# Row tiles for the second pass over the attention scores, three head pairs in turn, with the last pairs moved to the next turn of the loop

**Trace summary.** One profiled execution on the slowest core, in us unless ns is written; L12 is line 12 of the kernel. 1 busy time (PEld: TensorE's weight loads), 2 busy tenths in 40 slices (PEclk: granted clock), 3 DMA queues, 4 the chain that ended last, 5 costly groups with the idle time before them and its releaser, 6 DMA issues.

```text
span 499.2 us, 9385 instructions
## 1 busy us (share of the span) xinstructions
PE 408.2 (82%) x2138; PEld 325.9 (65%) x2139; DVE 250.1 (50%) x678; ACT 193.7 (39%) x355; POOL 197.4 (40%) x281
## 2 busy tenths in 40 slices
PE   3796979768786964389999797979888899999980
PEld 2664666555564442278888586868777788888870
DVE  3385667896888535623336135262626237323330
ACT  2353444332332222034447254443535347443430
POOL 1525455150515001224545256253535255555541
PEclk9798999897897756589999799897989799999996
DMA  8602013010301101611223425252435212222221
GB/s 292 229 2 84 1 43 116 13 42 0 127 6 37 44 0 43 223 33 26 42 43 63 169 43 184 48 182 39 154 78 151 75 38 43 43 43 38 37 40 13
DMA packets 21199, 36.54 MB, mean 73 GB/s; under 512 B 2560, under 2 KB 15360, under 8 KB 21184
## 3 DMA queue, kind: packets, MB, share of 16 engines
q1 hardware_dynamic: 14176, 26.50, 14.9%
q0 software_dynamic: 7008, 9.86, 11.6%
HBM read 27.11 MB, written 9.24 MB: 73 GB/s over the span
## 4 chain that ended last, share of the span: by engine, by line
PE 58%; DVE 12%; issue 10%; DMA 9%; POOL 4%; ACT 4%; POOLq 1%; ACTq 1%; DVEq 0%; SPq 0%
PE bankC L1391 10%; PE bankC L1112 7%; PE bankC L1114 7%; PE bankC L1113 7%; DMA xr<-rows,idx_g 7%; PE bankC L1392 5%; PE bankB L1369 4%; PE bankA L1361 2%; PE bankA L1201 2%; PE bankM L1288 2%; POOL idx_g L437 1%; PE bankB L1112 1%; PE bankB L1202 1%; DVE put L890 1%; POOL rstd L343 1%
## 5 line engine op out<-in xcount | busy, mean ns | idle before, releaser
L1391 PE MATMUL bankC<-dn_w,q_h 128*128 x288 | 114.1, 431 | 1.2 <-DVE q_l L1047 1.2
L1392 PE MATMUL bankC<-dn_w,q_l 128*128 x288 | 84.7, 294 | 0.0
L1391 PEld LDWEIGHTS bankC<-dn_w,q_h 128*128 128x128 f32 x288 | 59.0, 205 | 13.9 <-issue 1.4
L454 POOL DMA_INDIRECT out<-x2T,idx_s x36 | 58.0, 1611 | 21.5 <-issue 21.5
L1112 PE MATMUL bankC<-up_w,xnT_h 128*128 (+1 forms) x144 | 61.0, 424 | 0.9 <-DVE xnT_l L1041 0.9
L1392 PEld LDWEIGHTS bankC<-dn_w,q_l 128*128 128x128 f32 x288 | 59.0, 205 | 0.0
L1054 DVE SCALAR_TENSOR_TENSOR x2T<-bankC,gate,x2T 128x256 f32<-128x256 f32 x36 | 17.4, 483 | 81.5 <-ACT x2T L641 72.2
L1114 PE MATMUL bankC<-up_w,xnT_l 128*128 (+1 forms) x144 | 57.7, 401 | 0.0
L1113 PE MATMUL bankC<-up_w,xnT_h 128*128 (+1 forms) x144 | 57.3, 398 | 0.0
L636 ACT ACTIVATE raw<-bankC 128x512 f32<-128x512 f32 x72 | 43.1, 599 | 24.7 <-PE bankC L1114 24.7
L443 POOL DMA_INDIRECT xr<-rows,idx_g x38 | 42.5, 1117 | 23.5 <-issue 23.5
(11 more groups left out here) (210 smaller groups left out, 771.3 us busy)
## 6 DMA issues: line engine op xcount, KB each, us to landing
xall<-up SPq DMA_DIRECT2D x6, 1024.0 KB, 5.2
xall<-down SPq DMA_DIRECT2D x6, 1024.0 KB, 7.7
rows<-xr SPq DMA_DIRECT2D x4, 528.0 KB, 3.3
raw<-up SPq DMA_DIRECT2D x4, 512.0 KB, 4.0
raw<-down SPq DMA_DIRECT2D x4, 512.0 KB, 4.8
out<-xall SPq DMA_DIRECT2D x4, 512.0 KB, 2.8
xall<-x SPq DMA_DIRECT2D x1, 1536.0 KB, 8.7
cst<-const SPq DMA_DIRECT2D x1, 640.0 KB, 8.0
```

Of the source, the lines that this page charges most:

```text
L454: g.indirect_dma_start(out, bass.IndirectOffsetOnAxis(idx_s[:, 0:1], 0), y, None, bounds_check=T + P - 1, compute_op=ALU.add).then_inc(d_a ...
L1391: mm(bankC[:, 2, :], hT_h[:, o], wd, start=(m == 0), stop=False)
L1392: last = mm(bankC[:, 2, 0:D], hT_l[:, o], wd[:, 0:D], start=False, stop=(m == KF - 1))
```

**Old kernel.**

| what | before |
|---|---|
| median of 3 runs | 497.6 us (497.03 to 501.19) |
| the profiled execution's own time | 501.12 us |
| its span | 499.2 us |
| mean granted TensorE clock | 0.888 |
| TensorE matmul busy | 408.2 us (82%) |
| VectorE busy | 250.1 us (50%) |
| ScalarE busy | 193.7 us (39%) |
| GpSimd busy | 197.4 us (40%) |
| chain that ended last, by engine | PE 58%, DVE 12%, issue 10%, DMA 9%, POOL 4%, ACT 4% |

**Task.**

```python
def xattn(Q, K, V, Wq, bq, Wk, bk, Wv, bv, We, be):      # B = 4, L = 512, S = 64, H = 16 heads of E = 16
    q = (Q @ Wq + bq).reshape(B, L, H, E)
    k = (K @ Wk + bk).reshape(B, S, H, E)
    v = (V @ Wv + bv).reshape(B, S, H, E)
    scores = jnp.einsum('blhe,bshe->bhls', q, k)
    A = jax.nn.softmax(scale * scores, axis=-1)
    out = jnp.einsum('bhls,bshd->blhd', A, v).reshape(B, L, H * E)
    return out @ We + be
...
x = x + xattn(layernorm(x), ctx, ctx, ...)
x = x + ffn(layernorm(x), ...)     # 8 experts, top 2 of a softmax router, gelu
```

**Modification.** The features of a head pair are 32 rows, and the contraction runs over these rows alone: pair j uses rows 32(j % 4) to 32(j % 4) + 31 of the array. Up to three pairs are issued in turn, matmul kind by matmul kind, each to its own bank. The maxima and their selection matrix must then lie in each of the four groups of 32 rows, so VectorE writes them four times. Pairs 0 to 2 stay at the end of the turn; pairs 3 to 5 are computed at the beginning of the next, ahead of the first products with the values, and pairs 6 and 7 where 4 to 7 were. The exponential of pair 3 moves to the next turn too.

```diff
--- before.py
+++ after.py
@@ -81,7 +81,7 @@
     feat = part("feat").reshape(P, KD, P)
     for r in range(32):
         for j in range(8):
-            sel[r, j] = (r % H) == 2 * j + p // S
+            sel[r::32, j] = (r % H) == 2 * j + p // S
 
         head = 8 * (r // 2 % 2) + 2 * (r // 4 % 4) + r % 2
         for k in range(KD):
@@ -587,9 +587,10 @@
             max_turn(0)
             act.wait_ge(v_wsplit, 2)
             act.wait_ge(p_kv, 4)
-            exps(0, range(4))
+            exps(0, range(3))
 
             def batch(i):
+                exps(i - 1, range(3, 4))
                 av_copy(i - 1, 0)
                 x_high(i, 0)
                 exps(i - 1, range(4, 8))
@@ -601,13 +602,14 @@
                 att_high(i - 1)
                 high01(i)
                 max_turn(i)
-                exps(i, range(4))
+                exps(i, range(3))
                 x2_turn(i - 1)
                 logit_copy(i - 1)
                 router_exp(i - 1)
 
             with act.Fori(1, B) as i:
                 batch(i)
+            exps(B - 1, range(3, 4))
             av_copy(B - 1, 0)
             exps(B - 1, range(4, 8))
             den_copy(B - 1)
@@ -745,9 +747,11 @@
 
             def max_split(b):
                 dve.wait_ge(v_max, 8 * b + 8)
-                v.tensor_copy(nmx[:, :, 0:H].bitcast(F32R), nmax[:, :, :]).then_inc(v_nmh, 1)
+                copies = nmx[:, :, :].rearrange("p t (i x h) -> p t i x h", i=4, x=2)
+                four = nmax[:, :, :].rearrange("p t (a h) -> p t a h", a=1).broadcast_to([P, LT, 4, H])
+                v.tensor_copy(copies[:, :, :, 0, :].bitcast(F32R), four).then_inc(v_nmh, 1)
                 dve.wait_ge(v_nmh, b + 1)
-                v.tensor_tensor(nmx[:, :, H:2 * H].bitcast(F32R), nmax[:, :, :], nmx[:, :, 0:H], ALU.subtract)\
+                v.tensor_tensor(copies[:, :, :, 1, :].bitcast(F32R), four, copies[:, :, :, 0, :], ALU.subtract)\
                     .then_inc(v_nml, 1)
 
             def rden_split(b):
@@ -1176,17 +1180,23 @@
 
             def scores_turned(b, js):
 
+                def rows_of(j):
+                    i = j % 4
+                    return slice(32 * i, 32 * i + 32), j // 4, slice(2 * i, 2 * i + 2)
+
+                if js[0] == 0:
+                    pe.wait_ge(a_nmT, b + 1)
+                    pe.wait_ge(a_const, 4)
+                else:
+                    pe.wait_ge(a_exp, 8 * b + js[-1] - 2)
+                for n, (left, right) in enumerate(((kbd_h, q_h), (kbd_h, q_l), (kbd_l, q_h))):
+                    for j in js:
+                        r, k, h = rows_of(j)
+                        mm(bankC[:, j % 3, :], left[r, k, h, :].rearrange("p h s -> p (h s)"), right[r, k, :],
+                           start=(n == 0), stop=False)
                 for j in js:
-                    k, i = j // 4, j % 4
-                    if j == 0:
-                        pe.wait_ge(a_nmT, b + 1)
-                        pe.wait_ge(a_const, 4)
-                    if j >= 3:
-                        pe.wait_ge(a_exp, 8 * b + j - 2)
-                    kh = kbd_h[:, k, 2 * i:2 * i + 2, :].rearrange("p h s -> p (h s)")
-                    kl = kbd_l[:, k, 2 * i:2 * i + 2, :].rearrange("p h s -> p (h s)")
-                    three(bankC[:, j % 3, :], kh, kl, q_h[:, k, :], q_l[:, k, :], True, False)
-                    mm(bankC[:, j % 3, :], sel_r[:, j, :], nmxT[:, :], start=False, stop=True).then_inc(p_sT, 1)
+                    r = rows_of(j)[0]
+                    mm(bankC[:, j % 3, :], sel_r[r, j, :], nmxT[r, :], start=False, stop=True).then_inc(p_sT, 1)
 
             def values(b, js):
 
@@ -1301,12 +1311,13 @@
                 scores(0, t)
             values_of_two(1)
             max_turn(0)
-            scores_turned(0, range(4))
+            scores_turned(0, range(3))
 
             def batch(i, router):
+                scores_turned(i - 1, range(3, 6))
                 values(i - 1, range(4))
                 x_turn(i, 0)
-                scores_turned(i - 1, range(4, 8))
+                scores_turned(i - 1, range(6, 8))
                 x_turn(i, 1)
                 if router:
                     pe.wait_ge(a_exp, 8 * i - 2)
@@ -1322,7 +1333,7 @@
                 scores(i, 3)
                 project_out(i - 1)
                 max_turn(i)
-                scores_turned(i, range(4))
+                scores_turned(i, range(3))
                 x2_turn(i - 1)
                 if router:
                     slots(i - 2, 0)
@@ -1334,9 +1345,10 @@
             batch(1, False)
             with pe.Fori(2, B) as i:
                 batch(i, True)
+            scores_turned(B - 1, range(3, 6))
             values(B - 1, range(4))
             positions(B - 2, bankB1)
-            scores_turned(B - 1, range(4, 8))
+            scores_turned(B - 1, range(6, 8))
             slots(B - 2, 0)
             slots(B - 2, 1)
             values(B - 1, range(4, 8))
```

**Outcome.** Slower: a run takes 1.9% more time than it did.

| what | before | after |
|---|---|---|
| median | 498.46 us (10 runs, 495.18 to 502.27) | 508.37 us (10 runs, 504.05 to 510.1) |
| ratio, with its 95% interval | 1 | 1.0188 [1.0145, 1.0231] |
| profiled execution, its own time / its span | 501.12 / 499.2 us | 507.46 / 505.5 us |
| mean granted TensorE clock | 0.888 | 0.866 |
| TensorE matmul busy | 408.2 us | 402.6 us |

The kernel became slower by 1.9%, where +0.4% was forecast. Times of one kernel differ here by 1 to 2% from run to run; a ratio leaves out the runs that lie over 1.5% above the fastest of their kernel, so it is not always that of the medians.

The account below looks back on a forecast made before the run. The prediction took TensorE's waits in turn for VectorE, ScalarE and GpSimd as the bound. Turns 0.5 to 1.3 us longer, the first perhaps 0.5 to 1 shorter, last stretch about 1 longer: about +2 us, 499.5 us, range 494 to 504.

Parts of the forecast that it names:

- Row tiles run at once: Score matmuls on TensorE: three head pairs together cost about 0.95 us, and up to 18 us of TensorE time goes.
- The saving at the end of the turn: End of a turn: what pairs 0 to 3 save only lengthens TensorE's 3.83 us wait for a put of VectorE.
- The four-fold maxima: VectorE chain at the end of the turn: two maxima instructions write 256 elements, 0.4 us more for both, four times.
- The sum of +2 us: Whole attention: longer turns and last stretch, less a perhaps shorter first turn, make the kernel about 2 us slower.
- the first turn: First turn of the attention: perhaps 0.5 to 1 us shorter.
- the tail: Last stretch of the attention: about 1 us longer, since positions and puts follow the same values.
- The beginning of the turn: Pairs 3 to 5 ahead of the values cost about 1.8 us, pairs 6 and 7 save 2.8; a turn 0.5 to 1.3 longer.
- The clock of one turn: Beginning of the next turn: TensorE's clock is 0.54, so pairs 3 to 5 cost about 1.8 us, not 0.95.
- The wrong chain: Behind the values: two ScalarE copies, exponential, matmul group, two exponentials take about 4.1 us, against 4.7 to 5 before.
- The direction: Beginning of the turn: pairs 3 to 5 ahead of the values cost more than is saved behind; a turn gets longer.

**Why the prediction was wrong.**

**The main cause.** The change makes the kernel slower because it moves head pairs 3 to 5 of the second score pass ahead of the products with the values, where TensorE, ScalarE and VectorE hand over to each other and nothing hides them. With the full array and the move alone the kernel took 507.71 us, ratio 1.0167 [1.0118, 1.0217] to the kernel before; the whole change has 1.0188 [1.0145, 1.0231]. With the row tiles kept and all pairs back in their places it took 504.5 us (1.009 [1.0052, 1.0128]) in one job and 502.5 us (1.0009 [0.996, 1.0058]) in another, beside 507.92 us for the changed kernel on the same chip. Pair 3 stood at the end of the turn before, where in the later two of the three turns of the loop TensorE afterwards waits 3.8 us for VectorE's puts, so it was free there. Pairs 4 and 5 stood behind the first values, and what their leaving saves there was lost again by a collision of GpSimd with VectorE, told below. Where pairs 3 to 5 stand now, the turned logits, the values, ScalarE's copy of them, the turn of x and the next projection follow one upon the other. From the copy of the logits to that of the values the three turns take 2.6, 3.1 and 3.2 us more with the move alone, and 3.4, 1.0 and 1.9 us more with the whole change.

**Row tiles run at once: right.** It was said that three pairs would take 0.95 us together. From a standing start at the full clock they take 1.0 us (the starts of the four kinds are 0.34, 0.22 and 0.23 us apart, and the last kind lasts another 0.2 us or so), and one pair from a standing start took 1.03 us before. The Trainium skill, page "TensorE: Matmul & The Clock Gate", Part 3, has four row tiles at a speedup of 3.07 and three column tiles at 2.38; the trace here has three row tiles at 3.0. The up to 18 us that were to go from TensorE's time did not show in its busy time, which fell by 5.6 us only, with the mean granted clock down from 0.888 to 0.866.

**The saving at the end of the turn is off the path: right.** From the copy of the turned maxima to that of the logits the third turn takes 12.22 us before and 12.18 us after; TensorE's wait for the put went from 3.83 to 3.98 us, and 0.9 and 0.4 us of waits for the normed rows are new.

**The four-fold maxima: too high, and off the path.** 0.4 us more was estimated for both instructions, four times, on a chain of VectorE that would get later. From the start of the first to the end of the second it takes 0.75 us against 0.47, so 0.28 us, and none of it is waited for: from the start of the first to the start of TensorE's turn of the maxima it is 1.76 us before and after. The sum of +2 us has no term for it: it is made of the first turn (0.5 to 1 us less), two turns (0.5 to 1.3 us each) and the tail (1 us).

**The beginning of the turn: the term that failed.** It was said that a turn would get 0.5 to 1.3 us longer: about 1.8 us for three pairs ahead of the values at the low clock, less what the stretch behind them saves. The second turn became 4.1 us longer (from one copy of the turned maxima to the next 36.20 us before, 40.28 after), the third 2.4 us, and the tail to the first gather 1.9 us. Two things in it were wrong.

- The clock of one turn was taken for all. The forecast took the values as they were, in 3.7 us at a clock of 0.54, which is the third turn. In the second turn the clock before was 1.00 from 72 to 80 us and the values took 2.3 us; after the change it was 0.53, pairs 3 to 5 took 2.0 us and the values 3.9. From the logits' copy to that of the values the second turn grew by 3.4 us, the most of any piece.
- The wrong chain was taken behind the values. The forecast let ScalarE set the pace there, with two copies and the exponentials in about 4.1 us instead of 4.7 to 5, and that chain came out: from the end of the values to the end of the last exponential it is 4.2 us in the second turn against 4.9. But TensorE then waits for another. Pair 7 ends 3.0 us behind the values instead of 4.3, and it releases GpSimd's key blocks (the next batch's operands of the scores). 1.3 us sooner they fall on the last five router instructions of VectorE: 0.98 us from the first's start to the last's end before, 5.98 us after, and x's second low part behind them came 6.8 us later. TensorE waits 3.0 us in each of the two turns for the third of the five, and did not before. From the values' copy to the first matmul of the new batch's first score pass the two turns are 2.0 and 3.0 us longer; of these, 1.5 and 1.6 us come back in that pass, where the clock is 1.00 instead of 0.88 and 0.87, so that from the values' copy to the next turned maxima they grew by 0.5 and 1.4 us, instead of shrinking.

VectorE had lost about 2 us to GpSimd before as well, in another instruction (2.20 us for a 128x8 operation that takes 0.17 us elsewhere), with 2.5 us of TensorE's waiting for what VectorE writes behind it. With the key blocks of the changed kernel held back behind the router the five took 0.98 us again, but the collision moved to a copy of 8 elements, 2.27 us long, and the time was 505.92 us (1.0126 [1.0089, 1.0163]); with the old places and the same wait 506.01 us, no better than the old places without it. With the move alone, on the full array, TensorE waits 3.1 us for the same router instruction. So the collision is a part of the path and comes with the move; moving it by that wait brought nothing that the intervals show.

The direction held: the moved pairs cost more ahead of the values than they give back behind them. The tail was given 1 us and took 1.9, the turns 0.5 to 1.3 and took 4.1 and 2.4.

The Trainium skill, page "SBUF — State Buffer", section "SBUF: two separate sides", says of VectorE and GpSimd that "the shared pair is an exclusive lock, not a bandwidth split", taken by a VectorE operation with two SBUF inputs or in a two-port mode. The trace agrees with a lock as far as it goes: the router's last instruction started 0.12 us after a GpSimd operation of 2.36 us and took 2.29 us for 32 elements, while in the kernel before x's second low part, which reads PSUM, took its usual 0.69 us in the middle of GpSimd's key blocks.

**The first turn: the number came out, which may be luck.** 0.5 to 1 us shorter was said, 0.8 us in the profile. The profiles of other kernels have 34.4 to 37.6 us for that turn, and the changed kernel with matmuls added only behind that turn 37.2 us where the changed kernel has 35.1, so this term is within the scatter.

**What stays open.** Whether row tiles in the old places gain or lose anything: 1.009 and 1.0009 are the two ratios of one kernel, and the same order on the full array has 1.0036 [0.9998, 1.0073]. The medians of all 12 runs of the second job are 502.5 us with row tiles, 502.13 us with the full array and 499.93 us for the kernel before, about 0.5% from the lowest to the highest. The row tiles lower the clock there (0.50 against 0.89 and 1.00 in two stretches), which stands against the TensorE time that they save; that the one cancels the other was not shown by itself. In the profiled executions the first gather comes at 210.46 and 209.91 us with row tiles in the old places, at 205.56 us with the full array and at 205.93 us before, which speaks for a loss; but other runs of the same row-tiled kernel were up to 6.4 us shorter than the profiled one, so one execution does not decide it. Why the clock falls with row tiles stays open as well. Of the 9.9 us between the medians, 7.6 us are seen up to the first gather of the profiled executions; behind it that of the changed kernel is 1.3 us shorter, so the rest is not seen in them.

**What to carry to other kernels.**

A faster group of matmuls is worth what stands behind it. Here 2.8 us saved before a wait of 3.8 us was worth nothing, and 2 us put between engines that hand over to each other lengthened that piece by 1.0 to 3.4 us in every turn; ask of every moved block what waited there before and what waits there now. When an engine finishes sooner, list what its last signal releases, and look at which instructions of VectorE lie beside GpSimd's in the next microseconds: a small one took 0.2 us alone and up to 2.3 us there, and a wait that kept the two apart in one place only moved the meeting to another. And read the granted clock of every turn, not of one: the values' products ran in 2.3 us at a clock of 1.00 in one turn and in 3.7 us at 0.54 in the next.

**What the runs showed of the hardware.**

In the stretches compared here the lower clock stood beside the higher busy time. From 35 to 50 us, with row tiles in the old places, TensorE was busy for 11.59 of 15 us and had a clock of 0.50 (1.2 GHz); with the full array in the same order it was busy for 10.87 us and had 0.89. Full-array matmuls that nobody needs, 2.8 us at the end of a turn of the changed kernel, brought the clock of the 12 us from 68 us on, which had been between 0.50 and 0.67, to 1.00, and pairs 3 to 5 there from 2.0 to 1.1 us; the clock 50 us later was lower than without them (0.55 against 1.00 from 124 to 128 us). That is one execution; two of the changed kernel without them agree at 0.57 over the 12 us. The Trainium skill, page "TensorE: Matmul & The Clock Gate", Part 1, says that "the default state is throttled, and activity releases the throttle"; both levels are seen here, and tiles of 32 rows stood beside the lower one even while they and the column tiles kept TensorE busy.
